# Gate scores in the norm, norm by the statistics instruction, one-hot digits numbered in halves: a two-layer transformer kernel

### What does this kernel compute?

```python
def _layernorm(x, axis=-1, eps=1e-05):
    m = jnp.mean(x, axis=axis, keepdims=True)
    v = jnp.var(x, axis=axis, keepdims=True)
    return (x - m) / jnp.sqrt(v + eps)

# four times (attention and FFN of layers 0 and 1):
h = _layernorm(x, axis=-1) * (1 + c) + s
# FFN of layer 0: one expert of eight for each token, beside a shared expert
logits = xf @ Wg
idx = jnp.argmax(logits, axis=-1)
# FFN of layer 1: each expert takes its k = 256 best tokens of each sequence
scores = jnp.einsum('ntd,ed->nte', x, gate_w)
probs = jax.nn.softmax(scores, axis=-1)
g, m = jax.lax.top_k(probs.transpose(0, 2, 1), k)
```

### What does the change do?

Three parts. `norm` takes each tile's mean and variance with the statistics instruction on DVE (it gives mean and scaled variance of the even and of the odd elements, which small instructions then join), scales a tile with one instruction of two operations and per-token scalars, and no longer uses POOL and ACT's squares. The zeros that layer 0 needs are half as many and are written after the last scaling. `norm_modulate` loads the gate weights during the norm and makes the gate scores in the norm's block, after its transposes; the routing blocks begin with transposes of two quarters, and turn the other two after the transfer that DVE waits for. In layer 1 the one-hot digits are made in halves; POOL numbers the first half and ACT the second, tile by tile.

```diff
-def norm_modulate(core, c, layer, shift, scale, zeros=None):
+class Gate:
+    def __init__(self, s, weights):
+        self.weights = weights
+        self.wg = s.sbuf("wg", [P, NE], F32)
+        self.logits = s.psum("logits", [P, NT * 4, NE])
+        ...
+def norm_modulate(core, c, layer, shift, scale, gate, zeros=None):
...
+        norm(block, buffers, c, layer, shift, scale, zeros, modulated=modulated)
+        @block.sync
+        def _(sp):
+            sp.dma_start(gate.wg[:], gate.weights).then_inc(gate.loaded, 16)
+        @block.tensor
+        def _(pe):
+            pe.wait_ge(gate.loaded, 16)
+            for q in range(4):
+                pe.wait_ge(modulated, q + 1)
+                for t in range(q * NT // 4, (q + 1) * NT // 4):
+                    last = pe.matmul(gate.logits[:, t, :], c.hT[:, t * P:(t + 1) * P], gate.wg[:], start=True, stop=True)
+            last.then_inc(gate.scored, 1)
...
     @block.gpsimd
     def _(pool):
-        pool.wait_ge(step, 2)
-        pool.tensor_tensor(xc[:, halves[1], :], c.x[:, halves[1], :], bcast(mean[:, halves[1]]), ALU.subtract)\
-            .then_inc(centered[1], 1)
         if zeros is not None:
-            pool.memset(zeros, 0.0)
+            pool.wait_ge(xhat, 4)
+            pool.memset(zeros[:, 0:NE], 0.0)
     @block.vector
     def _(dve):
+        def link(instruction):
+            steps[0] += 1
+            instruction.then_inc(step, 1)
+            dve.wait_ge(step, steps[0])
+        def gather(half):
+            for t in range(half.start, half.stop):
+                last = dve.bn_stats(stats[:, t], c.x[:, t, :])
+            link(last)
+        def spread(i, half):
+            even, odd = stats[:, half, 0], stats[:, half, 1]
+            link(dve.tensor_tensor(gap[:, half], even[:, :, 1], odd[:, :, 1], ALU.subtract))
+            dve.tensor_tensor(mean[:, half], even[:, :, 1], odd[:, :, 1], ALU.add)
+            link(dve.tensor_tensor(gap[:, half], gap[:, half], gap[:, half], ALU.mult))
+            dve.tensor_tensor(var[:, half], even[:, :, 2], odd[:, :, 2], ALU.add)
+            link(dve.tensor_scalar(mean[:, half], mean[:, half], 0.5, None, ALU.mult))
+            link(dve.scalar_tensor_tensor(out=var[:, half], in0=gap[:, half], scalar=D / 4.0, in1=var[:, half],
+                                          op0=ALU.mult, op1=ALU.add))
+            steps[0] += 1
+            dve.tensor_scalar(var[:, half], var[:, half], 1.0 / D, EPS, ALU.mult, ALU.add).then_inc(step, 1)
+            rooted_after[i] = steps[0]
+        def scaled(i, half):
+            dve.wait_ge(rooted, i + 1)
+            link(dve.reciprocal(var[:, half], var[:, half]))
+            for t in range(half.start, half.stop):
+                last = dve.tensor_scalar(xc[:, t, :], c.x[:, t, :], mean[:, t:t + 1], var[:, t:t + 1],
+                                         ALU.subtract, ALU.mult)
+                if t % per_bank == per_bank - 1:
+                    last.then_inc(xhat, 1)
         wait(dve, x_ready)
-        ...
+        gather(halves[0])
+        spread(0, halves[0])
+        gather(halves[1])
+        if between is not None:
+            between(dve)
+        scaled(0, halves[0])
+        spread(1, halves[1])
+        scaled(1, halves[1])
     @block.scalar
     def _(act):
         for i, half in enumerate(halves):
-            act.wait_ge(centered[i], 1)
-            act.activation(sq[:, half, :], xc[:, half, :], ACT.Square).then_inc(squared, 1)
-        for i, half in enumerate(halves):
-            act.wait_ge(step, 4 + 2 * i)
+            act.wait_ge(step, rooted_after[i])
             act.activation(var[:, half], var[:, half], ACT.Sqrt).then_inc(rooted, 1)
...
# both routing blocks: wg, its load and the 16 score products leave; on PE, with turn(q) four transposes of hT:
+            turn(0)
+            turn(1)
             # route_top1: rank and count products; route_experts_choice: the transpose of prob
+            turn(2)
+            turn(3)
...
# route_experts_choice
+            act.wait_ge(tabled, 64)
+            act.wait_ge(step, 11)
+            for t in range(TPB, NT):
+                last = act.activation(hot_low[:, t], hot_low[:, t], ACT.Copy, scale=ids_f[:, t:t + 1])
+            last.then_inc(hot, 1)
...
-            numbered = hot_low[:].rearrange("p t e a -> p t (e a)")
-            pool.tensor_tensor(numbered, numbered, ids[:].unsqueeze(2).broadcast_to([P, NT, NE * A]), ALU.mult)\
-                .then_inc(hot, 1)
+            numbered = hot_low[:, 0:TPB].rearrange("p t e a -> p t (e a)")
+            pool.tensor_tensor(numbered, numbered, ids[:, 0:TPB].unsqueeze(2).broadcast_to([P, TPB, NE * A]), ALU.mult)\
+                .then_inc(hot_first, 1)
...
+            dve.tensor_copy(ids_f[:], ids[:])
...
+            one_hot(hot_low, low, 0).then_inc(step, 1)
+            one_hot(hot_low, low, 1).then_inc(step, 1)
+            one_hot(hot_high, high, 0).then_inc(hot_first, 1)
+            one_hot(hot_high, high, 1).then_inc(hot, 1)
```

More of the change, by code:

```diff
@@ L196, in _ @@
                 dve.tensor_copy(c.gate_b_all[:, layer], row_ps[layer][:])
-def norm_modulate(core, c, layer, shift, scale, zeros=None):
+class Gate:
[3 more added lines that the diff above has]
+        self.logits = s.psum("logits", [P, NT * 4, NE])
+        self.loaded = s.sem("gate_loaded")
+        self.scored = s.sem("gate_scored")
+def norm_modulate(core, c, layer, shift, scale, gate, zeros=None):
     with core.scope() as s:
@@ L202, in norm_modulate @@
         buffers = norm_buffers(s)
-        norm(s.block(), buffers, c, layer, shift, scale, zeros)
+        modulated = s.sem("modulated")
+        block = s.block()
+        norm(block, buffers, c, layer, shift, scale, zeros, modulated=modulated)
[10 more added lines that the diff above has]
+            last.then_inc(gate.scored, 1)
@@ L206, in norm_buffers @@
 def norm_buffers(s):
-    return ([s.sbuf(n, [P, NT, D], F32) for n in ("xc", "sq")], [s.sbuf(n, [P, NT], F32) for n in ("mean", "var")],
+    return (s.sbuf("xc", [P, NT, D], F32), s.sbuf("stats", [P, NT, 2, 3], F32),
+            [s.sbuf(n, [P, NT], F32) for n in ("mean", "gap", "var")],
             [s.psum(f"xT{i}", [P, BANK]) for i in range(4)],
-            [s.sem(n) for n in ("step", "squared", "rooted", "xhat", "turned")],
-            [s.sem(f"centered{i}") for i in range(B)])
+            [s.sem(n) for n in ("step", "rooted", "xhat", "turned")])
@@ L214, in norm @@
 def norm(block, buffers, c, layer, shift, scale, zeros=None, x_ready=None, ident_ready=None, mod_ready=None,
-         between=None):
+         between=None, modulated=None):
     mod = c.mod[layer]
-    (xc, sq), (mean, var), xT, (step, squared, rooted, xhat, turned), centered = buffers
+    xc, stats, (mean, gap, var), xT, (step, rooted, xhat, turned) = buffers
     per_bank = BANK // P
-    def bcast(v):
-        return v.unsqueeze(2).broadcast_to([P, v.shape[1], D])
     halves = [slice(b * TPB, (b + 1) * TPB) for b in range(B)]
+    rooted_after = [0, 0]
@@ L232, in _ @@
     def _(pool):
-        pool.wait_ge(step, 2)
-        pool.tensor_tensor(xc[:, halves[1], :], c.x[:, halves[1], :], bcast(mean[:, halves[1]]), ALU.subtract)\
-            .then_inc(centered[1], 1)
         if zeros is not None:
-            pool.memset(zeros, 0.0)
+            pool.wait_ge(xhat, 4)
+            pool.memset(zeros[:, 0:NE], 0.0)
     @block.vector
     def _(dve):
-        wait(dve, x_ready)
-        for half in halves:
-            last = dve.tensor_reduce(mean[:, half], c.x[:, half, :], AX_X, ALU.add)
@@ L244, in _ @@
[L244 to L249, removed]
-        for i, half in enumerate(halves):
[L251 to L263, removed]
+        steps = [0]
+        def link(instruction):
+            steps[0] += 1
+            instruction.then_inc(step, 1)
+            dve.wait_ge(step, steps[0])
@@ L276, in _ @@
             act.wait_ge(turned, q + 1)
-            act.activation(c.hT[:, q * BANK:(q + 1) * BANK], xT[q][:], ACT.Identity,
-                           bias=mod[:, shift, b:b + 1], scale=mod[:, scale, b:b + 1])
+            last = act.activation(c.hT[:, q * BANK:(q + 1) * BANK], xT[q][:], ACT.Identity,
+                                  bias=mod[:, shift, b:b + 1], scale=mod[:, scale, b:b + 1])
+            if modulated is not None:
+                last.then_inc(modulated, 1)
     @block.tensor
@@ L799, in __init__, with route_top1 @@
         self.down = s.sbuf("shared_down", [P, FC, D], F32)
-def route_top1(core, c, ins, r, zeros, w):
+def route_top1(core, c, ins, r, zeros, w, gate):
     with core.scope() as s:
-        wg = s.sbuf("wg", [P, NE], F32)
         best = s.sbuf("best", [P, NT], F32)
@@ L823, in route_top1 @@
         slot_f = s.sbuf("slot_f", [P, NT], F32)
-        logits = s.psum("logits", [P, NT * 4, NE])
         rank = s.psum("rank", [P, BANK])
@@ L827, in route_top1 @@
         hx = [s.psum(f"hx{i}", [P, BANK]) for i in range(4)]
```

(73 more changed lines are left out.)

### What does the profiler show before the change?

The page is one execution under the profiler, slowest core; times in us unless marked ns, Lnnn a source line. Parts: engine busy times, 40 slices in busy tenths (PEclk is TensorE's granted clock), DMA queues, the critical chain, the costliest instruction groups (busy, mean ns, idle before and its releaser), DMA issues. The chain is left out here.

```text
span 1297.2 us, 25798 instructions
## 1 busy us (share of the span) xinstructions
PE 1103.7 (85%) x9455; PEld 746.2 (58%) x9455; DVE 847.1 (65%) x1785; ACT 673.7 (52%) x1493; POOL 343.5 (26%) x362
## 2 busy tenths in 40 slices
PE   5799999999999999999958899487888888531898
PEld 4476777767677677777755796332333332331577
DVE  5787777777787777777743233688888883354343
ACT  3766666666666666666632112336777678400221
POOL 3433222222222222220014002380111111102672
PEclk9899999999999999999978999799999999655899
DMA  4101510010001001010014594122200000030342
GB/s 154 34 17 25 188 25 10 17 18 17 14 6 25 9 18 18 2 26 10 1 42 160 155 296 148 30 34 34 35 2 2 2 2 2 7 115 2 79 75 30
DMA packets 61987, 61.22 MB, mean 47 GB/s; under 512 B 17280, under 2 KB 52016, under 8 KB 61744
## 3 DMA queue, kind: packets, MB, share of 16 engines
q1 hardware_dynamic: 53776, 51.94, 15.1%
q0 software_dynamic: 4352, 5.38, 2.2%
q10 hardware_dynamic: 3744, 2.36, 0.6%
HBM read 40.51 MB, written 13.71 MB: 42 GB/s over the span
## 5 line engine op out<-in xcount | busy, mean ns | idle before, releaser
L717 ACT ACTIVATE prob<-score,negmax 128x128 f32<-128x128 f32 (+7 forms) x256 | 191.9, 749 | 41.1 <-DVE negmax L604 38.0
L604 DVE TENSOR_REDUCE negmax<-score 128x1 f32<-128x128 f32 (+7 forms) x256 | 192.1, 750 | 21.5 <-PE score L486 19.0
L1658 ACT ACTIVATE PT<-st 128x512 f32<-128x512 f32 (+3 forms) x360 | 154.8, 503 | 58.0 <-PE st L1560 55.2
L501 PE MATMUL probT_ps<-identf,prob 128*128 128x128 f32 x1152 | 175.2, 276 | 9.8 <-DVE probT L559 8.2
L501 PEld LDWEIGHTS probT_ps<-identf,prob 128*128 128x128 f32 x1152 | 129.5, 141 | 58.0 <-issue 47.0
L522 PE MATMUL ctx_ps<-probT,V 128*64 128x128 f32 x2304 | 154.0, 278 | 0.0
L1709 DVE TENSOR_REDUCE parts<-mx 128x2 f32<-128x1024 f32 (+3 forms) x160 | 137.4, 900 | 25.1 <-PE mx L1536 24.0
L559 ACT COPY probT<-probT_ps 128x128 f32<-128x128 f32 (+3 forms) x192 | 87.0, 453 | 125.0 <-PE probT_ps L501 87.5
L559 DVE COPY probT<-probT_ps 128x128 f32<-128x128 f32 (+3 forms) x192 | 112.2, 585 | 58.7 <-PE probT_ps L501 41.3
L522 PEld LDWEIGHTS ctx_ps<-probT,V 128*64 128x64 f32 x2304 | 123.1, 136 | 21.1 <-issue 20.0
L678 POOL TENSOR_TENSOR parts<-turned,parts 128x512 f16<-128x512 f32 x56 | 65.1, 1162 | 226.3 <-ACT parts L698 226.3
(11 more groups left out here) (293 smaller groups left out, 1977.6 us busy)
## 6 DMA issues: line engine op xcount, KB each, us to landing
w_expert<-stacked SPq DMA_DIRECT2D x24, 768.0 KB, 4.6
Qs<-QK SPq DMA_DIRECT2D x16, 256.0 KB, 3.7
stacked<-L_ffn_W SPq DMA_DIRECT2D x2, 2048.0 KB, 12.5
Qs<-QK SPq DMA_DIRECT2D x16, 128.0 KB, 2.6
Qs<-QK SPq DMA_DIRECT2D x32, 64.0 KB, 2.2
stacked<-L_ffn_W SPq DMA_DIRECT2D x8, 256.0 KB, 5.6
w_up<-L_ffn_w SPq DMA_DIRECT2D x8, 256.0 KB, 3.6
w_down<-L_ffn_w SPq DMA_DIRECT2D x8, 256.0 KB, 4.6
```

Of the source, the lines that this page charges most:

```text
L501: last = pe.transpose(probT_ps[q % 2][:, (j % 4) * P:(j % 4 + 1) * P], prob[m % 2][:, j * P:(j + 1) * P], c.identf[:])
L604: dve.tensor_reduce(negmax[:, m % 4:m % 4 + 1], score[m % 2][:, 0:width[m]], AX_X, ALU.max, negate=True).then_inc(maxed, 1)
L717: act.activation(prob[m % 2][:, 0:width[m]], score[m % 2][:, 0:width[m]], ACT.Exp, bias=negmax[:, m % 4:m % 4 + 1], accum_out=total[:, p % ...
L1658: act.activation(PT[e % RINGS][:, r, 0:width], score_bank(n)[:, 0:width], ACT.Exp)\
```

### How fast was the old version?

| what | value |
|---|---|
| time, median of 3 runs | 1301.08 us (1300.72 to 1303.81) |
| profiled execution, its own time | 1298.97 us |
| its span in the trace | 1297.2 us |
| busy: PE, DVE, ACT, POOL | 1103.7, 847.1, 673.7, 343.5 us |
| PE weight loads | 746.2 us |
| one norm: DVE mean pass of a half, DVE subtraction of a half, POOL subtraction of a half | 1.21, 1.22, 2.93 us |
| one norm: ACT square of a half, ACT write of one quarter of hT | 1.06, about 0.6 us |
| gate scores of 16 tiles on PE, each layer | 7.00 us |

### What was predicted before the run?

The change was taken to act in serial stretches, one engine working while others wait, so almost all removed work lies on the path. 9 + 2 + 1 + 4 = 16 us less gave 1285 us, range 1279 to 1293.

### What happened to the run time?

Run time went down by 0.55%.

The changed kernel takes 1293.48 us (median of 6 runs, 1292.60 to 1294.18), the kernel before 1300.33 us (6 runs): the ratio is 0.9945, 95% interval 0.9931 to 0.9959. That is 6.9 us less; about 16 were forecast. The traced spans are 1297.2 us before and 1290.1 us after, 7.1 us less, so the traces carry the answer.

A forecast was written before the change was run, and what follows sets the result against it.

The forecast's parts named there:

- The norms, forecast at 9 us: Four norms carried by DVE alone: 2.5 us less each, perhaps 1.5 in layer 1's attention, together 9 us.
- the 0.17 that was assumed: Norm on DVE: sixteen scalings at 0.17 us each, the last quarter scaled after about 9.2 us.
- the forecast 4 us: Norms before the two attentions: 2.5 us less in layer 0, perhaps 1.5 in layer 1, where weights are prepared beside it.
- The 7.00 us of scores stay, but start 3 us earlier: Gate scores on PE, after the norm's transposes: same 7.00 us, started some 3 us earlier against the norm's end.
- Giving back in the routing blocks: Table loads in layer 1, stores and weight loads in layer 0 take part back: scores gain 2 us and 1 us.
- The numbering, forecast at 4 us: Layer 1's one-hot digits: POOL's 5.51 us become 2.8, ACT does the rest beside it, PE starts 4 us earlier.
- The rival named, statistics at 0.8 us each: Norm on DVE: statistics cost 0.8 us instead of 0.2, four norms lose 9.6 us each, about 1323 us; slower 0.02.

The follow-up runs named there:

- the run with the filler first: Changed kernel with seven identity transposes on PE at the start of each norm, the 1.6 us gap left open: 1294.34 us, ratio 0.9936 (0.9916 to 0.9957).

### Why was the prediction wrong?

The forecast was 16 us less, summed from 9 us for the four norms, 3 us for moving the gate scores and 4 us for numbering the digits in halves. Measured were 6.9 us less (1293.48 against 1300.33). The main cause of the gain that came is layer 1's routing, which lasts 6.86 us less in the trace, of 7.1 us in the whole span: 2.75 us from scores that start before the norm's block has ended, 2.48 us from the numbering, 1.19 us from a shorter norm, and 0.44 us between. With the scores alone put back into the routing blocks, layer 1's routing was 3.05 us longer and the kernel took 1301.45 us, ratio 0.9982 (0.9955 to 1.0009) to the kernel before; some 6 us of that time are a longer attention in layer 1, whose code did not change. The main cause of the gain that did not come is the norm: of the 9.3 us missing in the stretches it is 7.5, the numbering 1.5 and layer 0's routing 1.4, while layer 1's scores gave 1.2 us more than forecast.

**The norms, forecast at 9 us, were the step that failed.** They gave about 1.5. With the old norm put back alone the kernel took 1294.91 us, ratio 0.9953 (0.9932 to 0.9974), which cannot be told from the changed kernel; the traced spans without layer 1's attention were 1016.1 and 1014.6 us.
- A size was off: the statistics took 0.21 us a tile, as estimated, but the scalings 0.27 us instead of the 0.17 that was assumed, eight in 2.14 us. Over sixteen that is 1.6 us, and before each routing the norm became 1.19 us shorter where 2.5 was forecast (the forecast's own 13.7 and 11 us are 2.7 apart). The assumed figure came from no row of such an instruction. The old scaling took 0.16 us a tile, but with four tiles in one instruction, and the nearest single row, 0.22 us, had constants where this one reads two scalars per token; which of the two makes the difference was not tried.
- A mechanism was missing, the pace of what follows: DVE now joins the second half's statistics only after it has scaled the first half, so PE's sixteen transposes, unbroken for 3.67 us before, became two groups of 2.14 us with 1.57 us between. What follows then ran at about half pace: the first four products of layer 0's attention took 3.39 us instead of 1.95, and layer 1's low-rank products 1.65 instead of 0.93. With the old norm back, both had their old times. In the two norms that stand before an attention the forecast 4 us became nothing or a loss: by the end of layer 0's attention +0.24 us, which is within scatter, and by the start of layer 1's +0.68 us.
- In layer 1's attention norm a third thing came in: ACT was still busy with the weights, so its square root came late and DVE waited 0.84 us for it.
- A run that only added work shows what the gap costs: with seven dummy transposes in it, the kernel took 1286.83 us, ratio 0.9880 (0.9839 to 0.9921) to the kernel before; the low-rank products took 0.93 us again, and the scores behind the norm 4.1 us instead of 6.8. With the same transposes several us earlier, the gap left open, the ratio was 0.9936 (0.9916 to 0.9957) and the scores took 6.83 us. Two limits: the quick scores are a gain that the kernel before never had, so these 7 us are not the missing part of the 9; and layer 0's first products stayed slow (3.43 us), so that for them the gap is not shown to be the cause. The Trainium skill, TensorE: Matmul & The Clock Gate, section "What's actually happening", says that "the default state is throttled, and activity releases the throttle". This case's rows agree in part: the granted clock is 0.84 to 0.86 over the scores where the gap ahead of them was filled. But it is 0.50 all through the scores of the changed kernel, 6.83 us in which PE did not pause, so not every kind of work released it here.

**"The 7.00 us of scores stay, but start 3 us earlier" was right**: they took 6.83 us, and their use began 2.6 to 2.8 us earlier against the norm's end. What was not asked is whether they had to take 7 us: they ran at the 1.2 GHz level before and after.

**Giving back in the routing blocks was half right.** In layer 1 a loss of 1 us was forecast from tables no longer hidden behind the scores; DVE waited only 0.50 us for them, and the stretch gained 0.44 us. In layer 0 the transfers did end the block, as forecast: 2.04 us after DVE, against 0.30 before. A further 1.23 us was lost in the shared expert's block behind it. That block begins with 4.9 us at the lower clock instead of 3.4, by which PE's last product there ends 0.75 us later against its start; the rest is within scatter, for the block's code took 27.6 and 27.7 us in two other traces, against 28.3 here and 27.1 in the kernel before. So layer 0 kept 0.79 us of its norm and scores in this trace, where 3.5 were forecast. With the three weight loads issued one block earlier, the next block began 0.30 us after DVE again.

**The numbering, forecast at 4 us, gave 2.48.** POOL's half ended at 1179.73 and PE could have started there; it started at 1180.87. It waited for DVE's first half of hot_high, the other one-hot digit, which began at 1177.90 inside POOL's instruction and took 2.91 us where the second half took 1.21. With ACT doing all the numbering, both took 1.22 us. The forecast read POOL's 5.51 us as work; 2.04 us of it was waiting for a DVE instruction that had begun 0.24 us before it. The Trainium skill, SBUF — State Buffer, section "Who interferes with whom", says that a DVE instruction with two inputs in SBUF contends with a GpSimd instruction that reads SBUF, and that the one issued second is blocked until the first is done. By that rule the first half should end 1.2 us after POOL's end, and it did, by 1.1 us.

**The rival named, statistics at 0.8 us each**, did not come: they took 0.21 us.

### What carries over to other kernels?

Splitting a stage in halves to start its consumer sooner can open a gap in PE's work, and PE's work behind the gap may then run at half pace; price the consumer at the clock that its rows would have, and try whether filling the gap pays. A long span on one of DVE and POOL can be a wait for the other, so halve it only after taking the neighbour's time out. And when a stage is taken away, ask what it was hiding: here transfers that had landed some 6 us before their block's end (issued last at 681.69, landed 4.0 us later, block over at 691.7) came to set it.

### What did the runs show of the hardware?

- The scores, issued without a pause for 6.83 us, ended with the granted clock at 0.50 as they had begun, also with the old norm, whose transposes ran unbroken for 3.7 us before them. With seven more transposes ahead of them it had risen, to 1.00 from about 671.7 to 675.2 in layer 0, and fell to 0.50 while the scores went on without a pause. So scores that fill PE's time, by the profile, neither raised the clock nor held it here. Why the old norm's run was enough for layer 1's low-rank products and not for the scores is open.
- Layer 1's attention, the same 2056 matrix instructions each time, varied by 6 us with the granted clock. Windows over it, before and in the run with the filler first:

```profile
842.30:1118.20 275.90, 234.00 (x2056) 88.45 (x2056) 201.99 (x278) 184.11 (x425) 69.07 (x70) 0.98 0.08 13
```

```profile
842.40:1124.20 281.80, 240.87 (x2056) 90.64 (x2057) 202.07 (x278) 184.28 (x426) 69.05 (x70) 0.95 0.08 13
```

  Only PE's busy time differs (6.9 us); DVE, ACT and POOL are the same to 0.2 us. What decides which of the two comes in an execution was not found.
- In these rows POOL and DVE shut each other out for whole instructions. POOL's half took 1.75 us counted from the end of the DVE instruction that it overlapped (1177.98 to 1179.73), its whole 3.47 us counted in the same way before (1185.11 to 1188.58): half the work in half the time, once the wait is taken out.
